# Four column groups and identity matmuls in the last attention, bf16 bias rows in the last expert layer

### Which function is being tuned?

```python
# fourth attention (queries 8 x 56 rows, keys 8 x 1500 rows, 16 heads of 16)
q = _fq_sym(q * scale, axis=-1); k = _fq_sym(k, axis=-1); v = _fq_sym(v, axis=2)
attn = jnp.einsum('bhqd,bhkd->bhqk', q, k)
attn = jax.nn.softmax(attn.astype(jnp.float32), axis=-1)
attn = _fq_unsigned(attn, axis=-1)      # 255 steps of each row's largest value
out = jnp.einsum('bhqk,bhkd->bhqd', attn, v)
x = x + tanh(g_xattn[3]) * (out @ Wp + bp)

# fourth expert layer: 16 routed experts (top 2) and 2 shared, D = 256, F = 128, x here is layernorm(x)
y = jax.nn.gelu(jnp.einsum('bsd,edf->bsef', x, g) + gb, approximate=False)
y = y * (jnp.einsum('bsd,edf->bsef', x, w1) + b1)
experts = jnp.einsum('bsef,efd->bsed', y, w2) + b2
aff = jax.nn.sigmoid(jnp.einsum('bsd,de->bse', x, wa))
topk_p, topk_i = jax.lax.top_k(aff, 2); topk_p = topk_p / jnp.sum(topk_p, axis=-1, keepdims=True)
combine = jnp.sum(jax.nn.one_hot(topk_i, E) * topk_p[..., None], axis=2)
out = x + sum(shared experts) + sum over e of combine[e] * experts[e]
```

### What was edited?

The weighted sums of the attention go to four groups of 32 output partitions of one bank instead of two, four head pairs at a time; each half is copied out and its groups are added by fp32 matmuls with a matrix of four stacked identities. The transposes read 128 columns instead of 125 (three of them zero or of the next tile). ScalarE copies every third chunk's transposed tiles instead of every second, and GpSimd rounds three of four chunks' values. Behind the loop, the division and the turning back use fewer operations, and `keep_busy` puts matmuls of a bf16 identity (512 columns, result unused) ahead of TensorE's waits. In the last expert layer the up bias comes as three bf16 parts in 54 rows, made once by VectorE ahead of the fourth attention's keys; the down bias's matmul moves from the second pair to behind the last up. `w_blkT` is copied by VectorE in the loop.

```diff
 
+    def keep_busy(self, n, bank):
+
+        for _ in range(n):
+            self.nc.tensor.matmul(self.ps[:, bank, :], self.ident16[:], self.ident16[:].unsqueeze(1).broadcast_to([128, 4, 128]), start=True, stop=True)
+
     def load_table(self, function):
...
         self.turn(pe)
+        self.P.keep_busy(self.bridge[1], self.bridge[2])
         pe.wait_ge(self.P.xnT_ready, 2 * self.n)
 
     def turn(self, pe):
         P, nc, n = self.P, self.P.nc, self.n
         pe.wait_ge(P.consts_loaded, 4 * 16)
+        P.keep_busy(self.bridge[0], self.bridge[2])
         pe.wait_ge(P.norm_xn, n)
...
-        self.norm = Norm(P, self.stage)
+        self.norm = Norm(P, self.stage, (12, 3, 3) if biased else (0, 0, None))
...
         if biased:
-            self.b_in, self.b_down = sb("b_in", [n, 2 * F]), sb("b_down", [n, D])
+            self.b_in, self.b_down = sb("b_in", [3 * n, 2 * F]), sb("b_down", [n, D])
+            self.b_rows, self.b_pick = sb("b_rows", [3 * n, 2 * F], BF16), sb("b_pick", [3 * n, n], BF16)
+            P.b_rows_ready = P.sem("b_rows_ready")
...
+            sp.dma_start(self.b_in[:], P.dram[f"f{k}_b_in_thrice"]).then_inc(P.ffn_loaded, 16)
             sp.dma_start(self.b_down[:], P.dram[f"f{k}_b_down"]).then_inc(P.ffn_loaded, 16)
...
         self.norm.tensor(pe)
         pe.wait_ge(P.ffn_loaded, 6 * 16)
+        if self.biased:
+            pe.wait_ge(P.b_rows_ready, 1)
...
                 for t in range(2):
                     e = 2 * i + t
-                    last = nc.tensor.matmul(self.up_ps[i % self.UP_RING][t * TP:(t + 1) * TP], P.ident[0:self.n, e:e + 1].broadcast_to([self.n, TP]),
-                                            self.b_in[:], start=False, stop=True)
+                    last = nc.tensor.matmul(self.up_ps[i % self.UP_RING][t * TP:(t + 1) * TP], self.b_pick[:, e:e + 1].broadcast_to([3 * self.n, TP]),
+                                            self.b_rows[:], start=False, stop=True)
             last.then_inc(P.up_done, 1)
 
...
                 last = nc.tensor.matmul(self.acc_ps[t * TP:(t + 1) * TP], self.hT[:, i % 2, t * TP:(t + 1) * TP], w_down[0:F, t, :],
-                                        start=(i == 0 and not (self.biased and t == 0)), stop=(i == self.n // 2 - 1))
+                                        start=(i == 0), stop=(i == self.n // 2 - 1))
             last.then_inc(P.down_done, 1)
 
         for i in range(self.n // 2 + self.LEAD + 1):
             if i < self.n // 2:
                 up(i)
-            if i == 1 and self.biased:
+            if i == self.n // 2 - 2 and self.biased:
 
                 pe.wait_ge(P.wT_wanted, 1)
                 nc.tensor.transpose(self.wT_ps, self.w_blk[:], P.ident[:]).then_inc(P.wT_done, 1)
+            if i == self.n // 2 and self.biased:
                 pe.wait_ge(P.wT_ready, 1)
-                nc.tensor.matmul(self.acc_ps[0:TP], self.w_blkT[:, 0:TP], self.b_down[:], start=True, stop=False)
+                nc.tensor.matmul(self.acc_ps[0:TP], self.w_blkT[:, 0:TP], self.b_down[:], start=False, stop=False)
             if 0 <= i - self.LEAD < self.n // 2:
                 turn(i - self.LEAD)
             if i > self.LEAD:
@@ -390,6 +402,9 @@
             wait(dve, P.turn_done, g - 1)
             nc.vector.scalar_tensor_tensor(self.h[:, i % 2, :], self.up_ps[i % self.UP_RING][:, self.F:2 * self.F], self.w_pair[:, i:i + 1],
                                            self.act_g[:, i % 2, :], ALU.mult, ALU.mult).then_inc(P.h_done, 1)
+            if self.biased and i == self.n // 2 - 3:
+                dve.wait_ge(P.wT_done, 1)
+                nc.vector.tensor_copy(self.w_blkT[:], self.wT_ps).then_inc(P.wT_ready, 1)
         dve.wait_ge(P.down_done, self.first + self.n // 2)
         nc.vector.tensor_copy(self.acc[:], self.acc_ps).then_inc(P.acc_ready, 1)
...
-            dve.wait_ge(P.wT_done, 1)
-            nc.vector.tensor_copy(self.w_blkT[:], self.wT_ps).then_inc(P.wT_ready, 1)
+
+    def split_bias(self, dve):
+
+        P, nc, link = self.P, self.P.nc, self.P.link
+        rows = slice(0, 3 * self.n)
+        dve.wait_ge(P.ffn_loaded, 6 * 16)
+        rest, part = P.acc[rows, 0:2 * self.F], P.h[:].bitcast(BF16).rearrange("p a n -> p (a n)")[rows, 0:2 * self.F]
+        link(nc.vector.tensor_copy(self.b_pick[:], P.thirds[rows, 3:3 + self.n]))
+        link(nc.vector.tensor_copy(rest, self.b_in[:]))
+        for x in range(3):
+            link(nc.vector.tensor_copy(part, rest))
+            if x == 0:
+                link(nc.vector.tensor_scalar(self.b_rows[:], part, P.thirds[rows, x:x + 1], None, ALU.mult))
+            else:
+                link(nc.vector.scalar_tensor_tensor(self.b_rows[:], part, P.thirds[rows, x:x + 1], self.b_rows[:], ALU.mult, ALU.add))
+            if x < 2:
+                link(nc.vector.tensor_tensor(rest, rest, part, ALU.subtract))
+        nc.vector.tensor_copy(rest[:, 0:1], self.b_in[:, 0:1]).then_inc(P.b_rows_ready, 1)
 
...
     CHUNK = 1000
     NC = B * T // CHUNK
-    TILES = CHUNK // KP
+    TILES, SPARE = CHUNK // KP, 128 - KP
     AHEAD = NC + 2
-    V_AHEAD = 3
+    BRIDGE = 5
+    GROUPS, HALF = 4, PAIRS // 2
+    V_AHEAD, BY_SCALAR, BY_VECTOR = 3, 3, 4
...
         self.score_ps = [P.ps[:, 2 + 2 * r:4 + 2 * r, 0:KC] for r in range(2)]
-        self.turn_ps = P.ps[0:KP, 6, :].bitcast(BF16).rearrange("p (n t) -> p n t", t=P2)
+        self.turn_ps = P.ps[:, 6, :].bitcast(BF16).rearrange("p (n t) -> p n t", t=P2)
         self.turned_steps = P.ps[0:KP, 6, :].bitcast(U16).rearrange("p (n a t) -> p n a t", a=2, t=TP)
-        self.out_ps = P.ps[:, 7, 0:4 * 2 * S].rearrange("p (b t) -> p b t", b=4)
+        self.sums_ps = P.ps[:, 7, 0:self.HALF * 2 * S].rearrange("p (b t) -> p b t", b=self.HALF)
+        self.out_ps = P.ps[:, 0, 0:2 * 2 * S].rearrange("p (h t) -> p h t", h=2)
 
...
-        self.steps = [s.sb(f"steps{r}", [P2, self.CHUNK], U16) for r in range(2)]
+        self.steps = [s.sb(f"steps{r}", [P2, self.CHUNK + self.SPARE], U16) for r in range(2)]
         self.r8T = [s.sb(f"r8T{r}", [KP, self.TILES, 2, S], BF16) for r in range(2)]
-        self.out, self.o = s.sb("out", [P2, 4, 128]), s.sb("o", [P2, 2, D])
+        self.out, self.o = s.sb("out", [P2, 2, 128]), s.sb("o", [P2, 2, 128])
+        self.sums_by_group, self.pick = s.sb("sums_by_group", [P2, 2, self.HALF, 2 * S]), s.sb("pick", [P2, 2 * HD])
         self.sums, self.den = s.sb("sums", [P2, self.PAIRS, self.NC]), s.sb("den", [P2, self.PAIRS])
...
 
         def turn(g):
             pe.wait_ge(self.exp_done, g + 1)
+            pe.wait_ge(self.spare_clear, 2)
             wait(pe, self.copied, g)
             bits = self.steps[g % 2][:].bitcast(BF16)
             for i in range(self.TILES):
-                last = nc.tensor.transpose(self.turn_ps[:, i, :], bits[:, i * KP:(i + 1) * KP], P.ident16[:])
+                last = nc.tensor.transpose(self.turn_ps[:, i, :], bits[:, i * KP:i * KP + 128], P.ident16[:])
             last.then_inc(self.turn_done, 1)
 
         def weigh(g):
             p, c = divmod(g, self.NC)
-            pe.wait_ge(self.v8_done, g + 1)
+            self.wait_rounded(pe, g)
             pe.wait_ge(self.copied, g + 1)
+            if g == self.HALF * self.NC:
+                pe.wait_ge(self.sums_taken, 1)
             for i in range(self.TILES):
-                row = (p % 2 * 2 + i % 2) * 2 * HD
-                last = nc.tensor.matmul(self.out_ps[row:row + 2 * HD, p // 2], self.v8[:, c * self.TILES + i, p, :], self.r8T[g % 2][:, i].rearrange("p a t -> p (a t)"),
-                                        start=(c == 0 and i < 2), stop=(c == self.NC - 1 and i >= self.TILES - 2), skip_group_check=True)
+                row = i % self.GROUPS * 2 * HD
+                last = nc.tensor.matmul(self.sums_ps[row:row + 2 * HD, p % self.HALF], self.v8[:, c * self.TILES + i, p, :], self.r8T[g % 2][:, i].rearrange("p a t -> p (a t)"),
+                                        start=(c == 0 and i < self.GROUPS), stop=(c == self.NC - 1 and i >= self.TILES - self.GROUPS), skip_group_check=True)
             last.then_inc(self.pv_done, 1)
+
+        def add_groups(h):
+            pe.wait_ge(self.sums_taken, h + 1)
+            pe.wait_ge(self.pick_ready, 1)
+            for b in range(self.HALF):
+                last = nc.tensor.matmul(self.out_ps[b * 2 * HD:(b + 1) * 2 * HD, h], self.pick[:], self.sums_by_group[:, h, b], start=(h == 0), stop=True,
+                                        skip_group_check=True)
+            last.then_inc(self.added, 1)
 
         chunks = self.PAIRS * self.NC
         for g in range(self.AHEAD):
...
                 first(g + self.AHEAD, 0)
             if g + 2 < chunks:
                 second(g + 2)
+            else:
+                P.keep_busy(2, 1)
             if g >= 1:
                 weigh(g - 1)
             if g + self.AHEAD < chunks:
                 first(g + self.AHEAD, 1)
+            if g == chunks - self.NC // 2:
```

(90 more changed lines are left out.)

### What does the profiler show before the change?

How to read it: one execution, slowest core, us unless ns; L and a number is a source line. 1 busy time by engine, 2 the same in 40 slices (tenths; PEclk the granted TensorE clock), 3 DMA queues, 4 the chain that set the end, 5 groups by cost and what they waited for, 6 DMA issues and landing times.

```text
span 715.2 us, 11369 instructions; the slowest of 8 cores (700.7 to 715.2 us)
## 1 busy us (share of the span) xinstructions
PE 622.9 (87%) x4184; PEld 337.9 (47%) x4184; DVE 452.4 (63%) x838; ACT 401.9 (56%) x665; POOL 170.0 (24%) x156
## 2 busy tenths in 40 slices
PE   2977877968897789899999999459999999998598
PEld 1555352434486544444444444223555655555343
DVE  1255437041245417989898989868999999994321
ACT  2234230832234365677777776413988888889311
POOL 2000000000000001444445454522334433343000
PEclk9998667869589799999999999755999999999659
DMA  8891050008910212357665674283333333364002
GB/s 214 258 259 30 1 130 4 1 0 214 254 39 0 71 48 86 81 156 149 174 153 171 144 179 150 86 233 112 109 105 103 106 103 108 109 222 154 2 0 92
DMA packets 52273, 82.47 MB, mean 115 GB/s; under 512 B 7368, under 2 KB 39048, under 8 KB 52218
## 3 DMA queue, kind: packets, MB, share of 16 engines
q1 hardware_dynamic: 52218, 81.74, 42.1%
HBM read 63.23 MB, written 18.49 MB: 114 GB/s over the span
## 4 chain that ended last, share of the span: by engine, by line
PE 65%; DVE 23%; ACT 5%; DMA 3%; issue 3%; SPq 1%; ACTq 0%; DVEq 0%
PE banks L1482 13%; PE banks L1205 10%; PE banks L1504 7%; DVE k_whole L1339 4%; PE banks L312 4%; PE banks L1513 4%; PE banks L929 3%; DVE k_scale L1334 3%; PE banks L332 3%; PE banks L1215 2%; DVE k_rest L1345 2%; DVE x_largest L1588 2%; DVE x_largest L863 2%; PE banks L540 2%; PE banks L545 2%
## 5 line engine op out<-in xcount | busy, mean ns | idle before, releaser
L1205 PE MATMUL banks<-k_wkv,k_ctx 128*125 128x512 f32 x384 | 170.7, 593 | 1.3 <-ACT banks L1256 1.3
L1560 ACT ACTIVATE x_steps<-banks,x_bias,q_pair_scale 128x1000 uint16<-128x1000 f32 x96 | 113.6, 1184 | 37.5 <-PE banks L1482 36.8
L1588 DVE TENSOR_REDUCE x_largest<-banks 128x1 f32<-128x500 f32 x192 | 123.2, 672 | 10.5 <-PE banks L1482 10.4
L1482 PE MATMUL banks<-x_kS,q_qS 96*128 96x500 bf16 x384 | 121.6, 398 | 3.1 <-DVE x_largest L1588 1.4
L1205 PEld LDWEIGHTS banks<-k_wkv,k_ctx 128*125 128x125 f32 x384 | 69.3, 188 | 79.3 <-issue 75.3
L1315 POOL TENSOR_TENSOR k_k<-k_scale,k_whole 125x1536 f32<-125x1536 f32 x16 | 44.9, 2807 | 237.4 <-DVE k_whole L1340 237.4
L1578 POOL TENSOR_TENSOR x_v_steps<-values,k_row 125x256 f32<-125x256 f32 x96 | 69.6, 727 | 115.9 <-DVE values L1605 113.8
L1504 PE MATMUL banks<-ident,x_steps 128*125 128x128 bf16 x768 | 61.1, 223 | 4.4 <-ACT x_r8T L1570 3.9
L1312 POOL TENSOR_TENSOR k_part<-k_rest,k_part 128x750 bf16<-128x750 f32 x32 | 49.9, 1562 | 57.8 <-ACT k_part L1274 57.8
L1504 PEld LDWEIGHTS banks<-ident,x_steps 128*125 128x125 bf16 x768 | 57.6, 139 | 11.2 <-issue 6.0
L1263 ACT ACTIVATE k_k<-banks 125x512 f32<-125x512 f32 x48 | 28.7, 598 | 51.0 <-PE banks L1205 51.0
(11 more groups left out here) (262 smaller groups left out, 869.6 us busy)
## 6 DMA issues: line engine op xcount, KB each, us to landing
k_parts<-k_part SPq DMA_DIRECT2D x48, 375.0 KB, 4.6
x_kS<-k_parts SPq DMA_DIRECT2D x144, 125.0 KB, 2.6
k_ctx<-in_all_ctxT SPq DMA_DIRECT2D x16, 750.0 KB, 6.3
w_in<-in_f_w_in SPq DMA_DIRECT2D x20, 384.0 KB
w_down<-in_f_w_down SPq DMA_DIRECT2D x20, 192.0 KB
w_in<-in_f_w_in SPq DMA_DIRECT2D x10, 352.0 KB
w_in<-in_f_w_in SPq DMA_DIRECT2D x6, 512.0 KB
w_down<-in_f_w_down SPq DMA_DIRECT2D x10, 176.0 KB
```

The costliest lines, as they stand in the source:

```text
L1205: last = nc.tensor.matmul(self.kv_ps[t // 2 % self.PAIR_RING][:, t % 2, :], self.ctx[s % self.CTX_RING][:, c, j * KP:(j + 1) * KP], self.w ...
L1482: return nc.tensor.matmul(bank, self.queries.qS[:, g // self.NC, :], slot[:, at:at + KC], start=True, stop=True)
L1560: nc.scalar.activation(self.steps[g % 2][:].rearrange("p (k n) -> p k n", k=2), self.score_ps[g % 2], ACT.Exp, bias=self.bias[:, p % 2:p % ...
L1588: nc.vector.tensor_reduce(self.largest[:, p % 2, 2 * c + k:2 * c + k + 1], self.first_bank(g, k), X_AXIS, ALU.max).then_inc(self.max_done, 1)
```

### How fast was the old version?

| what | before |
|---|---|
| median of three executions | 715.28 us (714.39 to 717.99) |
| the profiled execution | 716.97 us, span of its slowest core (core 3) 715.2 us |
| busy share of the span | PE 87%, DVE 63%, ACT 56%, POOL 24% |
| span of the other cores | 700.7 to 713.2 us |
| exponential, copy of transposed tiles on ACT (mean) | 1184 ns, 905 ns |
| row maximum of 500 columns, copy of transposed tiles, rounding of values on DVE (mean) | 672, 615, 283 ns |
| weighted sums of the 96 chunks, first and last start | 498.0 us, 667.4 us |
| up matmuls of one expert pair without bias, in the chain | 1.91 us at 684 us, 0.86 us at 708 us |
| transpose and down matmuls of one pair | 0.41 and 1.05 us at 695 us, 0.26 and 0.58 us at 708 us |
| first up matmuls of the expert layer | 680.91 us |
| transpose that needs the finished routing (line 342) | starts at 686.81 us, straight behind the second pair's up matmuls |
| last down matmul's end | 711.04 us |

### What did the forecast say?

It took TensorE's work, with all three engines nearly full, to bound the loop (about 1.69 us per chunk) and routing the expert layer. Savings of 8 + 2 + 2 + 10 = 22 us, taken as 21, gave 694 us, range 686 to 704.

### What happened to the run time?

New time over old: 0.9746, so faster.

The changed kernel is faster: the ratio of its time to that of the kernel before is 0.9746, with a 95% interval of 0.9702 to 0.9790, so 15 to 21 us of 715.2 are gone, 18 in the middle. In three of its six executions one or two dies ran at a lower clock; the other three took 696.10, 697.94 and 701.19 us, and the rows shown here come from core 7, on the undisturbed die of the profiled execution. Its span is 687.6 us; on the cores of one execution the loop begins up to 25 us apart, so stretches are compared, not spans.

The account below looks back on a forecast made before the run.

Parts of the forecast that it names:

- The loop: Attention's loop: about 1.69 us per chunk instead of 1.79 over some 80 chunks, 8 us saved.
- last 14 chunks: End of the attention's loop: ScalarE sets the pace there, and its fewer copies save about 2 us.
- the main step: Weighted sums in the attention's loop: four column groups cut their TensorE time per chunk from 0.30 to 0.20 us.
- Behind the loop up to the router: Up to the first expert matmul: fewer, faster matmuls save about 4 us, late-ending identity matmuls give 2 us back.
- bridges: Five identity matmuls ahead of each of three short waits behind the loop: they outlast the waits, costing 2 us.
- The expert layer: Last expert layer: five ups and nine turns and downs, 13.6 us with the down bias, end some 10 us earlier.
- a held clock: Behind the loop: identity matmuls hold TensorE at 2.4 GHz; a pair's up matmuls take 0.86 us instead of 1.91.
- the routing as new limit: Expert layer: routing, finished at most 5.9 us after the first up matmul, becomes what limits it.
- the bias at 0.2 us: Expert layer: a pair's up bias takes about 0.2 us instead of 1.05 at half and 0.58 at full clock.
- The other side: Whole kernel: clock not held, identity matmuls add 8 us, loop stays at VectorE's pace; 719 us, slower given chance 0.03.
- The bias split on VectorE: Ahead of the fourth attention's keys: splitting the up bias into bf16 parts should hide in VectorE's idle time.

### Why was the prediction right or wrong?

The forecast was 694 us, from 715.3, with 686 to 704 as range; by the ratio the changed kernel takes 697 us. It was right in its direction and range and 3 us too fast. Its sum was 22 us (the text took 21); the kernel saved 18.

- **The loop, forecast 8 us and 2 us in its last 14 chunks, measured 5.2 in all: the mis-sized term.** The price of the main step held. The eight weighted sums fell from 0.30 to 0.21 us (0.20 forecast), and with two column groups put back alone the loop was 3.8 us longer, 2.9 of them between exponentials 12 and 84 (of 0 to 95, one for each chunk). What failed is the step from prices to period: it took TensorE's work, 1.68 us, for the time of a chunk. That work came out at 1.63 us, but a chunk takes 1.754. (The 1.79 us before, from a count of matmul records, were also low: the starts of the exponentials give 1.82.) An exponential waits for its scores, and in TensorE's order these follow the transposes that need the exponential two chunks earlier; in the steady part two exponentials start 1.97 us apart with ScalarE's copy between them, and at least 1.52 without it. With the copy by ScalarE in every second chunk again, 12 chunks took the same 21.05 us as with every third: fewer copies on ScalarE brought nothing there, as the intervals without a copy grew from 1.53 to as much as 1.90. VectorE also came to 1.66 us per chunk, not 1.57. Halfway, the copy of the first half's sums makes 12 chunks 0.8 us longer. From exponential 84 to the last weighted sums, where 2 us were forecast for ScalarE's fewer copies, 21.8 us became 21.0, and 21.5 with a copy in every second chunk, so those fewer copies gave 0.5 us: an interval with VectorE's copy still takes 1.32 to 1.42 us there, since transposes and copy take turns at one bank. The rounding moved to GpSimd and the wider transposes were not run by themselves; some 1.2 of the 4.0 us between exponentials 12 and 84 are left for them.
- **Behind the loop up to the router, forecast 4 us less 2 for bridges (the identity matmuls ahead of a wait) that end late, measured 2.3.** The sum came out, its reason only in part. The turning back fell from 2.09 to 0.22 us, and the bridges end some 0.4 to 0.6 us late three times and 0.3 us once, 1.9 us. But with the identity matmuls put alone into the kernel before, its longer operations unchanged, this stretch took 10.5 us, against 13.1 before and 10.8 in the changed kernel. So the held clock gives all of the gain; the fewer and shorter operations, which save 1.3 us without identity matmuls (11.8 us), add nothing beside them, as the bridges outlast the shorter waits.
- **The expert layer, forecast 10 us, measured 11.8, the main share of the outcome.** From last router matmul to last down matmul it takes 19.3 us instead of 31.1. The forecast rested on a held clock, the routing as new limit, and the bias at 0.2 us (0.23 measured), and all three came. Its sizes were off in both directions, and that they nearly cancel is luck: the first transpose behind the routing came 4.2 us after the first up matmul and not 5.9, and what follows took 14.8 us instead of 13.6, since six pairs' up matmuls were left and not five. As to what holds the clock, the forecast named the identity matmuls alone. Without them the part from the last sums to the end takes 37.5 us, against 34.6 with them and 48.3 before, so they give 2.9 of 13.7 us. Put alone into the kernel before they gave 6.4 us on the median core and nothing on the worst, since the clock fell in the expert layer behind TensorE's wait for the routing.
- **The main cause of the outcome is the rebuilt order and cost of the biases in the expert layer.** With the identity matmuls in both kernels, the fp32 rows and the early down bias took 26.8 us and the new biases 19.3 us: 7.5 of the 11.8 us. With the identity matmuls in neither, 31.1 and 21.1 us: 10.0 us, in which the shorter operations ahead of the layer may have a part. The down bias no longer makes TensorE wait for the routing at the second pair: with that wait put back alone the clock fell on every core for 3.4 or 6.8 us and the layer took 4.0 us more. The bf16 rows, undone alone, cost 2.2 us, and the clock held. In the kernel before with identity matmuls, which has both undone, the clock was low for 6.8 to 23.9 us; this points to the fp32 rows prolonging what the wait begins, though its loop and the operations behind it also differed. Without identity matmuls the clock was low for 13.7 to 17.1 us instead of 30.7 to 34.1; how much of that shortening is the wait's and how much the rows' was not run, and stays open.
- **The other side, 719 us if bridges fail to hold the clock, did not occur.** On all eight cores the clock read 1.00 from the loop to the last down matmul. With the bridges left out the clock fell, and the kernel took 702.3 us (one execution), far below 719.
- **The bias split on VectorE** shows in no stretch that was compared; it stands ahead of the keys, and was not run by itself.

In the kernel without identity matmuls the clock rose from 0.50 at some 666 us, with TensorE busy for 5.00 of 5.00 us from 665 us on; with the down bias early it fell behind a stretch with 3.26 of 5.00 us busy. The Trainium skill's page "TensorE: Matmul & The Clock Gate", section "What's actually happening", puts it as "the default state is throttled, and activity releases the throttle". These two traces agree; but in the kernel before TensorE was busy for 9.63 of 10 us from 680 to 690 us and for 5.00 of 5 from 690 to 695, and the clock stayed at 0.50. What differed there, the fp32 rows, the wait or both, no run settles.

### What carries over to other kernels?

Read the granted clock along each serial tail, and look first for the one wait that TensorE meets in program order long before its result is needed: moving that wait behind work that is ready gave 4.0 us here, where leaving out all filler matmuls cost 2.9. Filler matmuls held the clock through the expert layer here only where the wait for the routing no longer stood at its second pair, and each that outlasts its wait is paid in full, so size them by the wait in the trace. In a loop with three nearly full engines, a cheaper part on the busiest can gain only a share of its price (0.47 of 1.1 us for 12 chunks here): read the intervals between the starts of one recurring instruction before moving work from one engine to another.

### What was not expected of the hardware?

The same rounding of 125x256 values that VectorE did in 283 ns in the kernel before takes GpSimd 1068 ns, 3.8 times as long. This is its row in the changed kernel, core 7, 530 to 610 us: what, count | busy us, mean ns | idle us before.

```profile
L1646 POOL TENSOR_SCALAR values<-x_v_steps 125x256 bf16<-125x256 f32 x34 | 36.3, 1068 | 3.0
```

It costs nothing here: GpSimd is busy for 33.69 of 40 us, and from 530 to 610 us no engine waits for it. The Trainium skill's page "GPSIMD Engine Reference", section "Elementwise — side-by-side cycle accounting", gives 1.96 times VectorE's time for a two-input fp32 add of 2048 elements; this operation has one input and 256 elements per partition, and the ratio measured here is larger; for it the measurement decides.

The weight loads of the transposes fell from a mean of 137 ns to 97 when they read 128 columns instead of 125 (lines by shape; first the kernel before, then core 7 of the changed kernel from 530 to 610 us):

```profile
L1504 PEld LDWEIGHTS banks<-ident,x_steps 128*125 128x125 bf16 x176 | 13.2, 137 | 1.0
L1541 PEld LDWEIGHTS banks<-ident,x_steps 128*128 128x128 bf16 x360 | 22.2, 97 | 7.1 <-issue 4.6
```

The Trainium skill's page "TensorE: Matmul & The Clock Gate", section "Weight-path perf modes — Fast Weight Load (FWL) and DoubleRow", says that fast weight load is on when the number of weights is 128 and the type is not fp32; the 40 ns agree with it. In the chain the eight transposes still take 0.46 us, so the shorter loads, which overlap the matmuls, do not show there.
